# The end part of a perceiver kernel rewritten: host-laid weights, row norms of three batches inside the last step, one masked query product, row sums from a column of ones

### What does this kernel compute?

```python
def _L0_xattn_ref(...):                       # 4 layers, B = 4 batches, F = 128 rows, T = 2048 keys
    ...
    return _norm(x)                           # (x - m) / (s + EPS)
def _L0_attn_ref(embeddings, Wq, bq, Wk, bk, Wv, bv, Wo, bo):    # H = 16 heads of DK = 8
    q = jnp.einsum('bsd,hdk->bhsk', embeddings, Wq) + bq[None, :, None, :]   # k and v alike
    ...
    scores = jnp.einsum('bhqk,bhsk->bhqs', q, k) / jnp.sqrt(jnp.float32(dk))
    causal_mask = jnp.triu(jnp.ones((s, s), dtype=bool), k=1)
    scores = jnp.where(causal_mask, jnp.float32(-1000000000.0), scores)
    weights = jax.nn.softmax(scores, axis=-1)
    ctx = jnp.einsum('bhqs,bhsk->bhqk', weights, v)
    concat = ctx.transpose(0, 2, 1, 3).reshape(b, s, d)
    return concat @ Wo + bo
def _L0_ffn_ref(x, gate_w, w1, b1, w2, b2):   # E = 8 experts of 512, the top 2 by softmax
    ...
    for e in range(E):
        h = jax.nn.silu(jnp.einsum('bsh,hf->bsf', x, w1[e]) + b1[e])
        y = jnp.einsum('bsf,fh->bsh', h, w2[e]) + b2[e]
        out = out + y * comb_w[..., e:e + 1]
    return out
x = x + _L0_xattn_ref(_layernorm(x, axis=-1), ctx_1024, ...)
x = x + _L0_attn_ref(_layernorm(x, axis=-1), ...)
x = x + _L0_ffn_ref(_layernorm(x, axis=-1), ...)
```

### Which lines change?

The host lays the end part's small inputs into one tile of 128 rows, loaded over the side tile at the start of the last step, and the experts' weights into two loads. The final norm, sum and layer norm of batches 0, 1 and 2 are computed inside the last step; batch 3's follow in the end part. One query product is copied four times, each time masked to one of four heads by a column of scales, and one key product serves all. The exponentials no longer write sums, and the scaling of the att tile is gone: the value product writes 8 columns and a row sum for each head, by a column of ones, and the quotient is taken there. The result is turned once more ahead of the output product. Turns wait on quarters of the exponentials, and copies are shared between ScalarE and VectorE. Three quarters of the first hidden product are issued for three batches ahead of the fourth. The keep-warm products are gone.

```diff
+_WIDE = (("w_q", 128), ("w_k", 128), ("w_v", 128), ("w_o", 128), ("x_in0", B * D), ("gate_t", NE), ("b1_t", NE * FC),
+         ("b_q", 1), ("b_k", 1), ("b_v", 128), ("b_o", 128), ("xn", B * D), ("xn_t", B * F), ("one_of_four", 4), ("b_q4", 4))
+TAIL = {n: (sum(w for _, w in _WIDE[:i]), sum(w for _, w in _WIDE[:i + 1])) for i, (n, _) in enumerate(_WIDE)}
+TAIL_IN = TAIL["b_o"][1]
...
+            if kind == LAST:
+                sp.wait_ge(unit_ready, at(s, UNITS, 0))
+                sp.dma_start(side[:, 0:TAIL_IN], a["tail_inputs"]).then_inc(tail_in, 16)
...
+        def early_root(n, b, e):
+            pool.wait_ge(early_dev, n)
+            k = b.stop - b.start
+            pool.tensor_tensor(rdev[:, b], dev[:, b], half[:, e:e + 1].to_broadcast([128, k]), ALU.pow).then_inc(early_pow, 1)
...
+                if kind == LAST and j in (6, 9):
+                    early_root(1 + (j == 9), slice(0, 2), int(j == 9))
...
             if kind == LAST:
                 add_pair(s, 5)
+                early_root(3, slice(2, 3), 0)
                 base(s)
+                early_root(4, slice(2, 3), 1)
                 root(1, s + 1)
...
+        def early_first(s, j, bs):
+            dve.wait_ge(small_out_v, small_count(kind_of(s), s, j, "v"))
+            for b in range(bs.start, bs.stop):
+                early_moments(b)
+            dve.tensor_copy(dev[:, bs], moments[:, bs, 1]).then_inc(early_dev, 1)
+        def early_second(n, bs):
+            dve.wait_ge(early_pow, n)
+            chain(dve.tensor_scalar(rdev[:, bs], rdev[:, bs], NORM_EPS, None, ALU.add))
+            settle()
+            chain(dve.reciprocal(rdev[:, bs], rdev[:, bs]))
+            settle()
+            for b in range(bs.start, bs.stop):
+                chain(dve.tensor_scalar(xn[:, b, :], x_all[:, b, :], moments[:, b, 0:1], rdev[:, b:b + 1],
+                                        ALU.subtract, ALU.mult))
+            settle()
+            dve.wait_ge(tail_in, 16)
+            x0 = tail("x_in0").rearrange("p (b d) -> p b d", b=B)
+            chain(dve.tensor_tensor(x_all[:, bs, :], xn[:, bs, :], x0[:, bs, :], ALU.add))
+            settle()
+            for b in range(bs.start, bs.stop):
+                early_moments(b)
+            dve.tensor_scalar(dev[:, bs], moments[:, bs, 1], LN_EPS, None, ALU.add).then_inc(early_dev, 1)
+        def early_third(n, bs):
+            dve.wait_ge(early_pow, n)
+            for b in range(bs.start, bs.stop):
+                dve.tensor_scalar(xn[:, b, :], x_all[:, b, :], moments[:, b, 0:1], rdev[:, b:b + 1], ALU.subtract, ALU.mult)
...
+                if kind == LAST:
+                    if j == 5:
+                        early_first(s - 1, 14, slice(0, 2))
+                    elif j == 8:
+                        early_second(1, slice(0, 2))
+                    elif j == 11:
+                        early_third(2, slice(0, 2))
+                        chain(dve.tensor_reduce(tail("one_of_four"), ident[:, :].rearrange("p (j v k) -> p v j k", v=4, k=SK), AX.XY, ALU.add))
+                        settle()
+                        dve.tensor_scalar(tail("b_q4"), tail("one_of_four"), tail("b_q"), None, ALU.mult)
+                    elif j == 15:
+                        early_first(s, 14, slice(2, 3))
+                    elif j == 18:
+                        early_second(3, slice(2, 3))
+                    elif j == 21:
+                        early_third(4, slice(2, 3))
...
+        sp.dma_start(w1[:, :, :], a["ffn_w1"]).then_inc(moe_in, 16)
+        sp.dma_start(w2[:, :, :], a["ffn_w2"]).then_inc(moe_in, 16)
         sp.dma_start(b2[:, :], a["L0_ffn_b2"]).then_inc(moe_in, 16)
...
-        for n in range(3):
+        pool.memset(v_one[:, :, :, SK], 1.0).then_inc(ones_in, 1)
+        for n, (b, e) in enumerate(((LB, 0), (LB, 1)) + tuple((b, 1) for b in range(B))):
             pool.wait_ge(dev_in, n + 1)
-            pool.tensor_tensor(rdev[:, :], dev[:, :], half[:, (n > 0):(n > 0) + 1].to_broadcast([128, B]),
-                               ALU.pow).then_inc(powed2, 1)
+            pool.tensor_tensor(rdev[:, b:b + 1], dev[:, b:b + 1], half[:, e:e + 1], ALU.pow).then_inc(powed2, 1)
             if n == 1:
-                pool.memset(v_wide[:, :], 0.0).then_inc(zeroed, 1)
...
-        keep_warm(26, 3)
...
-        keep_warm(6, 3)
...
-            mm = pe.matmul(o, ones[0:1, :], b_v[0:1, :], start=False, stop=True, skip_group_check=True)
...
         def logits(b):
-            if b >= 1:
+            if b == 0:
+                pe.wait_ge(pa_out_a, 3)
+                pe.wait_ge(pa_out_v, 3)
+            else:
                 pe.wait_ge(s_taken, b)
+            if b == LB:
+                pe.wait_ge(pb_out_a, 5)
             for c in range(4):
                 for j in range(4):
                     r = slice(32 * j, 32 * j + 32)
-                    mm = pe.matmul(ps_a[:, j, c * 128:(c + 1) * 128], qh[r, c, b * 128:(b + 1) * 128],
-                                   kh[r, c, b * 128:(b + 1) * 128], start=True, stop=True)
+                    mm = pe.matmul(ps_a[:, j, c * 128:(c + 1) * 128], q4[r, c, b * 128:(b + 1) * 128],
+                                   kh[r, b * 128:(b + 1) * 128], start=True, stop=True)
             mm.then_inc(s_ready, 1)
...
-        keep_warm(10, 0)
...
-        keep_warm(20, 0)
...
+        def turn(b, q):
+            n = 4 * b + q
+            pe.wait_ge(s_exp, n + 1)
+            if n >= 3:
+                turned_out(pe, n - 3)
+            for c in range(4):
+                mm = pe.transpose(ps_b[:, n % 3, c * 128:(c + 1) * 128], att[:, b % 2, 4 * q + c, :], ident[:, :])
+            mm.then_inc(t_ready, 1)
+        def mix(b):
+            for q in (2, 3):
+                turned_out(pe, 4 * b + q)
             if b >= 1:
                 pe.wait_ge(o_out, b)
             for h in range(SH):
-                real = 4 * (h % 4) + h // 4
-                mm = pe.matmul(ps_b[:, 3, 0:128], v_wide[:, (b * SH + real) * 128:(b * SH + real + 1) * 128],
-                               att_t[:, h, :], start=h == 0, stop=h == SH - 1)
+                mm = pe.matmul(ps_b[:, 3, 16 * h:16 * h + SK + 1], att_t[:, b % 2, h, :], v_one[:, b, h, :],
+                               start=True, stop=True)
             mm.then_inc(m_ready, 1)
+        def turn_mixed(b):
+            pe.wait_ge(m_scaled, b + 1)
+            pe.transpose(ps_b[:, 3, 256:384], mixed[:, :], ident[:, :]).then_inc(m_turned, 1)
+        def project(b):
+            pe.wait_ge(m_out, b + 1)
+            pe.matmul(ps_b[:, 3, 384:512], mixed_t[:, :], w_o, start=True, stop=True).then_inc(o_ready, 1)
+        pe.wait_ge(tail_in, 16)
+        for b in range(LB):
+            mm = pe.transpose(ps_a[:, 0, b * 128:(b + 1) * 128], xn[:, b, :], ident[:, :])
+        mm.then_inc(turned_first, 1)
+        pe.wait_ge(xt_first, 1)
+        pe.matmul(ps_a[:, 2, ALL], w_q, xn_t[:, ALL], start=True, stop=True).then_inc(first_q, 1)
+        pe.matmul(ps_a[:, 0, ALL], w_q, xn_t[:, ALL], start=True, stop=True).then_inc(first_q2, 1)
+        pe.matmul(ps_a[:, 1, ALL], w_k, xn_t[:, ALL], start=True, stop=True).then_inc(first_k, 1)
+        for b in range(LB):
+            mm = pe.matmul(ps_a[:, 3, b * 128:(b + 1) * 128], xn_t[:, b * 128:(b + 1) * 128], w_v, start=True, stop=True)
+        mm.then_inc(first_v, 1)
+        logits(0)
+        logits(1)
+        for q in range(4):
+            turn(0, q)
+        pe.wait_ge(row_last, 1)
+        pe.transpose(ps_b[:, 3, 0:128], xn[:, LB, :], ident[:, :]).then_inc(turned_last, 1)
+        logits(2)
+        pe.wait_ge(xt_last, 1)
+        pe.matmul(ps_b[:, 3, 128:256], w_q, xn_t[:, END], start=True, stop=True)
+        pe.matmul(ps_b[:, 3, 256:384], w_k, xn_t[:, END], start=True, stop=True)
+        pe.matmul(ps_b[:, 3, 384:512], xn_t[:, END], w_v, start=True, stop=True).then_inc(pb_last, 1)
+        pe.wait_ge(pb_out_a, 5)
+        pe.wait_ge(pb_out_v, 1)
+        pe.wait_ge(ones_in, 1)
+        for b in range(B):
+            mix(b)
             if b + 1 < B:
...
-            pe.matmul(ps_b[:, 3, 128:256], ones[0:1, :], b_o[0:1, :], start=False, stop=True).then_inc(o_ready, 1)
...
-        keep_warm(16, 0)
...
+                turn(b + 1, 0)
+                turn(b + 1, 1)
+            turn_mixed(b)
+            if b == 0:
+                logits(LB)
+            if b + 1 < B:
+                turn(b + 1, 2)
+                turn(b + 1, 3)
+            project(b)
+        def turn_rows(b, bank):
+            pe.wait_ge(rows_n, b + 1)
+            return pe.transpose(ps_a[:, bank, b * 128:(b + 1) * 128], xn[:, b, :], ident[:, :])
+        def gates(b):
+            return pe.matmul(ps_b[:, 3, b * NE:(b + 1) * NE], xn_t[:, b * 128:(b + 1) * 128], gate_t, start=True, stop=True)
+        def hidden_part(e, c, cols):
+            return pe.matmul(ps_a[:, c, cols], w1[:, e, c * 128:(c + 1) * 128], xn_t[:, cols], start=True, stop=True)
+        for b in range(LB):
+            mm = turn_rows(b, 0)
```

(230 more changed lines are left out.)

177 lines of the change are left out of this document (26 added, 151 removed).

### What does the profiler show before the change?

How to read it: one execution, slowest core, us unless ns; L and a number is a source line. 1 busy time by engine, 2 the same in 40 slices (tenths; PEclk the granted TensorE clock), 3 DMA queues, 4 the chain that set the end, 5 groups by cost and what they waited for, 6 DMA issues and landing times. The chain is left out here.

```text
span 2172.6 us, 34414 instructions
## 1 busy us (share of the span) xinstructions
PE 1956.2 (90%) x12305; PEld 1292.6 (59%) x12305; DVE 1911.6 (88%) x2880; ACT 1779.9 (82%) x1752; POOL 1777.8 (82%) x1025
## 2 busy tenths in 40 slices
PE   3769989998999999998999999989998999997789
PEld 3745556565656566655656565656565666665577
DVE  6989999999999999999999999999998999742541
ACT  5778989898989899988989898989898999632343
POOL 3428989999999989998989899999999899996200
PEclk8578999999999999999999999999999999998789
DMA  6738999989999999989999998999999989896300
GB/s 206 272 110 157 168 187 170 182 167 184 184 186 188 176 184 168 186 166 174 170 201 171 190 174 180 169 181 184 188 188 169 183 149 171 158 159 111 88 1 6
DMA packets 1100893, 359.02 MB, mean 165 GB/s; under 512 B 1075310, under 2 KB 1087284, under 8 KB 1092404
## 3 DMA queue, kind: packets, MB, share of 16 engines
q1 hardware_dynamic: 1096316, 356.61, 83.2%
q10 hardware_dynamic: 4408, 0.22, 0.1%
HBM read 75.47 MB, written 12.85 MB: 41 GB/s over the span
## 5 line engine op out<-in xcount | busy, mean ns | idle before, releaser
L503 ACT ACTIVATE unit<-side,gw_all 128x2048 f32<-128x2048 f32 x480 | 1003.4, 2091 | 149.3 <-DVE ps_g L602 146.2
L293 POOL TENSOR_TENSOR part<-probs,part 128x1024 f16<-128x1024 f32 x512 | 1105.7, 2181 | 20.5 <-DMA probs_t<-part 1.3
L602 DVE SCALAR_TENSOR_TENSOR ps_g<-unit,gw_all,ps_g 128x1536 f32<-128x1536 f32 x450 | 937.0, 2082 | 0.0
L404 PE MATMUL ps_u<-probs_t,ctx_h 128*128 128x256 f16 x6144 | 758.4, 274 | 44.0 <-DMA probs_t<-part 43.0
L381 PE MATMUL ps_s<-ctx_t,q_t 128*128 128x512 f16 x2976 | 732.5, 382 | 65.3 <-DVE tops L640 62.4
L404 PEld LDWEIGHTS ps_u<-probs_t,ctx_h 128*128 128x128 f16 x6144 | 597.8, 98 | 235.8 <-issue 76.6
L640 DVE CUSTOM_DVE_ANT_0 probs<-ps_s,bias 128x1024 f32<-128x1024 f32 x496 | 605.4, 1220 | 34.9 <-issue 29.4
L284 POOL CAST part<-probs 128x2048 f16<-128x2048 f32 x256 | 484.4, 1892 | 98.5 <-ACT probs L558 91.9
L381 PEld LDWEIGHTS ps_s<-ctx_t,q_t 128*128 128x128 f16 x2976 | 273.1, 98 | 476.7 <-DVE tops L640 178.1
L558 ACT ACTIVATE probs<-probs,negmax 128x2048 f32<-128x2048 f32 x256 | 510.7, 1995 | 39.7 <-DVE negmax L673 39.6
L417 PE MATMUL ps_g<-unit,diag 128*128 128x512 f32 x450 | 233.3, 600 | 5.7 <-DVE ps_g L602 5.7
(11 more groups left out here) (199 smaller groups left out, 1373.3 us busy)
## 6 DMA issues: line engine op xcount, KB each, us to landing
side<-in_fside_BxSxS SPq DMA_DIRECT2D x16, 1024.0 KB, 7.2
mask<-in_mask_Bx1x1xS_ff SPq DMA_DIRECT2D x16, 1024.0 KB, 6.6
ctx_h<-ctx_parts SPq DMA_DIRECT2D x15, 1024.0 KB, 6.2
probs_t<-part SPq DMA_TRANSPOSE x512, 4.5
ctx_parts<-ctx_h SPq DMA_DIRECT2D x4, 1024.0 KB, 6.7
score_weights<-w_score SPq DMA_DIRECT2D x4, 1024.0 KB, 4.4
value_weights<-w_value SPq DMA_DIRECT2D x4, 1024.0 KB, 4.8
w<-in_L_ffn_w SPq DMA_DIRECT2D x16, 256.0 KB
```

The lines of the kernel that those rows point to most:

```text
L293: pool.tensor_tensor(part[:, j % 2, 1, lo:hi], probs[:, j % 2, lo:hi], part[:, j % 2, 0, lo:hi], ALU.subtract).then_inc(done, 1)
L404: mm = pe.matmul(out, ctx_h[:, of % 2, c_part, k, :], probs_t[:, pair % 2, p_part, k, :, :].rearrange("p h f -> p (h f)"), start=k == 0 an ...
L503: act.activation(unit[:, m % 2, :], side[:, lo:lo + T], ACT.Relu, scale=gw(to, k), bias=gw(to, K + k)).then_inc(unit_ready, 1)
L602: dve.scalar_tensor_tensor(out=bias[:, 1 - par, :] if m == K - 1 else ps_g[:, 0:hi], in0=unit[:, m % 2, 0:hi], scalar=gw(s + 1, 2 * K + m) ...
```

### What were the times without the change?

| what | value |
|---|---|
| median of three runs | 2178.43 us |
| profiled execution, its own time | 2174.42 us |
| its span | 2172.6 us |
| busy over the span: PE, DVE, ACT, POOL | 1956.2, 1911.6, 1779.9, 1777.8 us |
| 1930 to 1970 us: PE, DVE, ACT, POOL busy of 40 us | 35.88, 16.55, 17.26, 39.52 us |
| granted TensorE clock, 2029 to 2046, 2046 to 2064, 2064 to 2084, 2084 to 2105 us | 0.77, 0.82, 0.84, 0.74 |
| granted TensorE clock, 2105 to 2118, 2118 to 2169 us | 1.00, 1.00 |
| mean of one 128x512 product at line 1146, with w_q, with w_k | 1012, 592 ns |
| VectorE per batch: mask and scale, maximum, sign | 2289, 2286, 174 ns |

### Faster or slower?

The kernel now needs 0.72% less time.

| | before | after |
|---|---|---|
| median, runs beside each other | 2177.68 us (4 runs) | 2161.16 us (4 runs) |
| ratio, 95% interval | | 0.9928 [0.9906, 0.9951] |
| on another chip, median | 2170.15 us (13 runs) | 2162.56 us (10 runs) |
| ratio there, 95% interval | | 0.9963 [0.9945, 0.9981] |
| span of the profiled execution | 2172.6 us | 2162.7 us |

The kernel became faster by some 8 to 17 us, where 47 us were forecast. That was 2012.01 to 2117.81 us before, 105.8 us, and 2015.18 to 2107.87 us after, 92.7 us.

What follows compares the result with a forecast made beforehand. Until 2110.84 us it saw no full engine but a serial chain of VectorE, TensorE and ScalarE, with only the experts bound by TensorE. Savings of 27 + 24 - 4 = 47 us gave 2130 us, 8 times in 10 between 2118 and 2143.

Steps and rivals of the forecast that it cites:

- The front: Start of the end part, up to the first logits: norms, turns, products and fill go, 6 us replaces them; about 27 us saved.
- Attention: End part, 2045.19 to 2110.84 us: cheaper exponentials, no att multiplications, earlier turns and an overlapped last norm save 24 us in all.
- remote threat to the experts: Experts all at TensorE's low clock, about 40 us, plus last-step transposes stalled 12 us: 2183 us; chance of slower 0.02.
- The exponentials: In attention: without sums each falls from 391 ns by about 192 ns; 64 of them return about 12 us.
- The multiplications of the whole att tile: In attention: four multiplications of 2.29 us each go, 9 us, and the turns can begin after a quarter.
- The first hidden product under the last norm: End of attention: the last norm overlaps with most of the first hidden product of 6.97 us, about 4 us.
- The last step: Last cross attention step: gets about 4 us from GpSimd's two more powers, VectorE's 3 us pieces and the tail input load.

### Why was the prediction wrong?

The main cause of the outcome: the change took TensorE's clock away in attention. From the first logits to the experts' first output product the mean granted clock fell from 0.84 to 0.64, and the stretch became 13.0 us longer, where 24 us less were forecast. The kernel is faster only because its front part saves more than that costs. With value products of 128 columns and 48 keep-warm products (products without use that fill TensorE's waits), and nothing else changed, that clock was 0.95, and the end part, from the block boundary to the experts' first output product, fell from 92.5 or 92.7 us (two traces) to 76.0 us; the ratio to the kernel before was 0.9881, where it had been 0.9928 and 0.9963 in the two comparisons without them. The clock is the largest part of the miss and not all of it: even so the stretch took 68.9 us, 3.7 less than the 72.6 before.

- **The front, forecast at 27 us saved: right.** From the block boundary to the first logits it went from 33.2 to 7.1 us, 26.1 us saved. The norms of three batches, five of the eight query and key products (the prediction counted six, but the query product is computed twice) and the 7 us fill really lay on the path. The work in their place was put at 6 us and took 7.1.
- **Attention, forecast at 24 us saved: the step that failed, sign included.** From the first logits to the experts' first output product the kernel went from 72.6 to 85.6 us, 13.0 us more. The prediction took the value products as unchanged, "16 weight loads per batch", and thought of the low clock only as a remote threat to the experts. The experts did run at the full clock and took 54.8 us both before and after the change; the clock was lost ahead of them. In the stretch from 2061.0 to 2067.9 us TensorE was busy for 6.90 of 6.90 us with 9-column products and had a granted clock of 0.50, its 1.2 GHz level; before the change, busy 3.70 of 3.70 us (2099.70 to 2103.40) with 128-column products, it had 1.00. So 16 value products took 6.97 us after the change in three of the four batches (5.80 in the other), and 3.8 to 4.0 us before in three of four (6.32 in the other); the 64 turns of the probabilities beside them took 16.4 in place of 11.7 us. On the chain that ended last the value products came to 26.7 us, and to 7.7 before.
- **Which half of the change took the clock: both, and they nearly add up.** Value products of 128 columns alone brought the end part from 92.7 to 82.5 us, 48 keep-warm products alone to 84.7, both to 76.0. Value products of 9 columns put into the old kernel (all but the first of each 16), with all its 78 keep-warm products, made its end part 12.0 us longer though TensorE had less to do. The Trainium skill, on the page "TensorE: Matmul & The Clock Gate", section "What's actually happening", says that a hardware monitor sets the clock by how busy TensorE has been; the idle gaps here agree with it (behind a wait of 3.96 us the wide products, too, began slow and took 6.56 us), but the narrow products show that a TensorE without a gap in the profile's busy column can still be held at 0.50.
- **The exponentials, forecast at 192 ns less each: less than half.** They went from 388 to 302 ns from one to the next, 86 ns. The accumulator's read of 192 ns lay in part inside the exponential's own 391 ns, so 64 of them could return 5.5 us and not 12.
- **The multiplications of the whole att tile, forecast at 9 us: about half lay on the path.** All four of 2.29 us are gone, but before the change the chain that ended last held only two of them (from 2080.42 and 2094.11 us), 4.5 us; the other two ran beside ScalarE's exponentials or TensorE's products. What their removal returned was not measured by itself.
- **The first hidden product under the last norm, forecast at 4 us: not earned.** From the end of the last batch's output product to the experts' first output product it was 13.0 us before (2104.80 to 2117.81) and 13.4 us after (2094.43 to 2107.87). The early part of it ran at the low clock (3.95 us for three products of 384 columns, against 2.20 with the clock restored), and the gate's products, its exponential and ScalarE's table load of 1.28 us now stand ahead of the first hidden activation on the chain.
- **Order of the programs, not in the prediction: 3 us.** TensorE waited for an addition that VectorE did behind the fourth batch's 4.8 us of mask and maxima. Moving the addition ahead, at the restored clock, cut the end part from 76.0 to 72.8 us in one trace of each. The same pattern stands, untried, ahead of the first value product: TensorE was idle for 4.07 us until VectorE had added the fourth batch's values (from 2042.08 us), behind 4.8 us of mask and maxima, though the first batch's product does not use them.
- **The last step, forecast at 4 us more: right in kind, 2.1 us in the traces before and after.** In the six traces of kernels with the new last step it took 139.6 to 144.0 us against 137.9 before; what chooses within that range was not tried.

The traces add up: -26.1 for the front, +13.0 for attention, +2.1 for the last step, +1.1 for the repeated part ahead of it, in which nothing changed, are -9.9 us, the difference of the spans. Of the 37 us that attention fell short by, 16.7 came back with the clock, which then stood above that of the old kernel (0.95 against 0.84), and 3.2 with the order. By their rows some 6.5 are the exponentials and 2.4 the hidden product (with the clock restored that stretch took 11.4 us, 1.6 less than before and not 4). The rest, about 8 us, was not isolated: candidates on the chain are the multiplications that had not been on the path, the wait of 4.07 us for the fourth batch's values in the middle of attention, and the extra turn and copy per batch.

### What carries over to other kernels?

Before making TensorE's products smaller or dropping its idle-time ones, read the granted clock of that stretch and price the stretch at both levels: here 9 columns in place of 128 saved 0.1 us for 16 float32 products at the full clock (3.71 against 3.81 us), with TensorE's weight loads busy for 3.50 of 3.50 us in the narrow run, and cost the whole stretch its clock. Price the removal of a suboperation (a sum written beside an exponential) by the pitch of the instructions around it and not by its own row. Where three engines take turns, follow the new order of each engine's program once to the end: an addition of 0.3 us behind 4.8 us of unrelated work sets the pace.

### What did the runs show of the hardware that was not expected?

- TensorE can be busy without a gap for 6.9 us (2061.0 to 2067.9 us after the change) and keep a granted clock of 0.50, when its products have 9 columns. With 128 columns in the same places the clock rose within the run (6.56, 5.68, 5.19, 5.44 us for 16; from 0.50 to 0.87 or more in the last three).
- At the same clock, 16 float32 products of 9 columns and of 128 columns take nearly the same: 3.71 against 3.81 us at a granted clock of 1.00. At 0.50 the narrow ones took 6.93 to 6.99 us, in the new kernel and in the old one made narrow.
- The 192 ns that the profile shows for the read of a sum behind an exponential cost 86 ns from one exponential to the next (388 against 302 ns).
- Some small VectorE operations stretch while GpSimd works: a scalar addition on 128x2 elements took 1.53 us in the last step, and the same line on 128x1 took 0.14 us at a moment when GpSimd idled; four normalisations of 128x128 took 7.59 us beside GpSimd's 7.04 us fill of the old kernel's value matrix, and 1.12 us a little earlier. The Trainium skill, on the page "SBUF — State Buffer", section "Who interferes with whom", calls the port pair of the two an exclusive lock held for a whole instruction; both traces agree with that.
